# One core, vision tower with shared and routed experts: the routed down projection as three fp16 products, forty slot tiles written out, expert splits divided anew

### Which function is being tuned?

```python
def _swiglu_all(x, gw, uw, dw):
    g = jnp.einsum('th,eih->tei', x, gw)
    u = jnp.einsum('th,eih->tei', x, uw)
    h = jax.nn.silu(g) * u
    return jnp.einsum('tei,ehi->teh', h, dw)
...
    B, S, H = hidden_states.shape
    T = B * S
    x = hidden_states.reshape(T, H)
    router_logits = x @ gate_w.T
    scores = jax.nn.softmax(router_logits, axis=-1)
    _, topk_idx = jax.lax.top_k(scores, TOP_K)
    topk_w = jnp.take_along_axis(scores, topk_idx, axis=-1)
    topk_w = topk_w / (topk_w.sum(axis=-1, keepdims=True) + 1e-08)
...
    routed_all = _swiglu_all(x, routed_gate, routed_up, routed_down)
    routed_out = jnp.einsum('teh,te->th', routed_all, combine)
    shared_all = _swiglu_all(x, shared_gate, shared_up, shared_down)
    shared_out = shared_all.sum(axis=1) / NS
    out = (shared_out + routed_out).reshape(B, S, H)
...
h = h + _L0_ffn_ref(_layernorm(h, axis=-1), ...)
```

### What was edited?

The down weights of the routed experts are scaled by a factor, which is found from their norms in the kernel (squares on ScalarE, one product on TensorE, a short chain on VectorE). They are then kept as a high and a low fp16 part; ScalarE scales them and makes the high part, VectorE the low one, six experts of eight ahead of the slot tiles and two beside slot tiles 5 to 7. The transposed hidden values are halved the same way, the high part by ScalarE, the low one by VectorE. For each of the six chunks TensorE now takes one fp16 product of 384 columns (high hidden values with both parts of the weights) and one of 192 columns (low hidden values with the high part). The output goes to a bank of the tile's own gate and up products, as a sum of high terms and a sum of low terms, which VectorE adds in two instructions. The scales are taken back in the combining weights. TensorE's slot tiles are all written out, with no loop, and the second tile's row transposes move in between the products of the first. More of the gate and up parts are made ahead of the slot tiles, in another order, and six of the sixteen low parts are made by GpSimd.

```diff
@@ -62,8 +62,9 @@
 NORM = (NS + NE) * D * ROW // P // NORM_PIECES
 COLS = 6
 EARLY_PIECES = NORM_PIECES - 2 * (2 * TRIPLES - WARM)
-SPLIT_FROM = 12
+SPLIT_FROM = 13
 QKV_FROM = TRIPLES + 1
+LOW_UP = 2048.0
 
 
 class Chain:
...
@@ -435,16 +460,27 @@
 
 
 
-        FIRST_SPLIT = 3
-        split_at = {at_: divmod(p, 2) for p, at_ in enumerate([(1, 5), (2, 2), (2, 4), (3, 0), (3, 3), (3, 5)])}
-        assert len(split_at) == 2 * FIRST_SPLIT
-
-        def split_beside(tile):
-
-            e = tile - 1 + FIRST_SPLIT
-            return [(e, 0), (e, 1)] if tile > 0 and e < NE else []
-
-        PEEL = (NE - FIRST_SPLIT + 2) // 2
+        split_at = {(1, 5): 0, (2, 2): 1, (2, 4): 3, (3, 0): 5, (3, 2): 7}
+        high_at = {(2, 2): 2, (2, 5): 4, (3, 1): 6}
+        squares_at = {(1, 1): (0, 1), (1, 2): (2, 3), (1, 3): (4, 5), (1, 4): (6,), (1, 5): (7,)}
+        down_scaled_at = {(2, 3): 0, (2, 4): 1, (3, 0): 2, (3, 2): 3, (3, 3): 4, (3, 4): 5}
+        down_split_at = {(2, 5): 0, (3, 1): 1, (3, 3): 2, (3, 4): 3, (3, 5): 4}
+        high_beside = {1: (8, 9), 2: (10, 11), 3: (12, 13), 4: (14, 15)}
+        low_beside = {1: 8, 2: 9, 3: 11, 4: 13, 5: 15}
+        early_by_pool = (2, 4, 6)
+        low_by_pool = {2: 10, 3: 12, 4: 14}
+        down_scaled_beside = {5: 6, 6: 7}
+        down_beside = {6: 6, 7: 7}
+        PEEL = NE // 2
+
+        def lows_ready(p):
+
+            by_pool = sum(q <= p for q in (*early_by_pool, *low_by_pool.values()))
+            return p + 1 - by_pool, by_pool
+
+        def down_raw(e):
+
+            return dn_raw[:, e] if e < NE - 1 else dn_last[:]
 
         def unit(s, b, c):
             return s * (CLASS_UNIT + 1) + b * FC + c
...
@@ -588,11 +625,27 @@
             pool.wait_ge(s_rows, 16 * (B + 1))
             pool.wait_ge(s_xnp, 2 * NT)
             pool.dma_start(rows_sb[:], c_rows).then_inc(s_ids, 16)
+            pool.dma_start(dn_last[:], ex_dn[NE - 1]).then_inc(s_exdlast, 16)
             for j in range(2):
                 pool.wait_ge(s_tilehot, j + 1)
                 nc.gpsimd.tensor_tensor(tile_hot[:, j], tile_hot[:, j],
                                         rows_sb[:, P:].rearrange("p (t a) -> p t a", a=1).to_broadcast([P, NT, SLOT_TILES]),
                                         ALU.mult).then_inc(s_hot, 1)
+
+            raw_flat = ex_raw[:].rearrange("p e k n -> p (e k n)")
+
+            def first_rows_low(n, e):
+                pool.wait_ge(s_exhigh, 2 * e + 1)
+                pool.wait_ge(s_exlow, lows_ready((3 * e + 1) // 2 - 1)[0])
+                at_, raw = e * SPLIT, raw_flat[:, 2 * e * ROW:(2 * e + 1) * ROW]
+                nc.gpsimd.tensor_scalar(raw, raw, w_up[:], 1.0, ALU.mult, ALU.mult).then_inc(s_exscaled, 1)
+                pool.wait_ge(s_exscaled, n + 1)
+                if n > 0:
+                    pool.wait_ge(s_exlowp, n)
+                nc.gpsimd.tensor_tensor(ex16[:, at_ + ROW:at_ + 2 * ROW], raw, ex16[:, at_:at_ + ROW], ALU.subtract).then_inc(s_exlowp, 1)
+
+            for n, p in enumerate(early_by_pool):
+                first_rows_low(n, p // 2)
 
             def gather_rows(j):
                 nc.gpsimd.indirect_dma_start(
...
@@ -621,6 +674,8 @@
                 if j >= 2:
                     pool.wait_ge(s_xt, j - 1)
                 gather_rows(j)
+                if j - 2 in low_by_pool:
+                    first_rows_low(len(early_by_pool) + [*low_by_pool].index(j - 2), low_by_pool[j - 2] // 2)
                 p = j - SPLIT_FROM
                 if p == 0:
                     pool.wait_ge(s_shw[1], 16 * 4)
...
@@ -845,14 +900,40 @@
 
             def high_part(p):
 
-                e, part = p
+                e, part = divmod(p, 2)
                 if part == 0 and e % (NE // 2) == 0:
                     act.wait_ge(s_exw[2 * e // NE], 16 * 3 * NE // 2)
                 if e + part > 0:
-                    act.wait_ge(s_exlow, (3 * e + 2 * part) // 2)
+                    by_dve, by_pool = lows_ready((3 * e + 2 * part) // 2 - 1)
+                    act.wait_ge(s_exlow, by_dve)
+                    if by_pool > 0:
+                        act.wait_ge(s_exlowp, by_pool)
                 nc.scalar.activation(ex16[:, bass.ds(e * SPLIT + part * (2 * ROW), ROW)], raw_flat[:, bass.ds((2 * e + part) * ROW, ROW)], ACT.Copy,
                                      scale=w_up[:]).then_inc(s_exhigh, 1)
 
+            def down_squares(e):
+
+                if e == 0:
+                    act.wait_ge(s_exd, 16 * (NE - 1))
+                elif e == NE - 1:
+                    act.wait_ge(s_exdlast, 16)
+                if e > 0:
+                    act.wait_ge(s_dnsq, e)
+                nc.scalar.activation(dn16[:, 0].rearrange("p c a d -> p (c a d)")[:, 0:FC * D], down_raw(e).rearrange("p c d -> p (c d)"), ACT.Square,
+                                     accum_out=dn_norms[:, e:e + 1]).then_inc(s_dnsq, 1)
+
+            def down_high(e):
+
+                act.wait_ge(s_dnscaled, e + 1)
+                if e > 0:
+                    act.wait_ge(s_dnlow, e)
+                nc.scalar.activation(dn16[:, e, :, 0], down_raw(e), ACT.Copy, scale=1.0 / LOW_UP).then_inc(s_dnhigh, 1)
+
+            def down_scaled(e):
+
+                if e == 0:
+                    act.wait_ge(s_dnup, 2)
+                nc.scalar.activation(down_raw(e), down_raw(e), ACT.Copy, scale=dn_up[:]).then_inc(s_dnscaled, 1)
 
             for c in range(2):
                 silu_chunk(unit(0, 0, c), c, sh_h)
...
@@ -871,7 +952,15 @@
                 for c in range(FC):
                     if (b, c) in split_at:
                         high_part(split_at[b, c])
+                    if (b, c) in high_at:
+                        high_part(high_at[b, c])
                     silu_chunk(unit(0, b, c), c, sh_h)
+                    if (b, c) in down_split_at:
+                        down_high(down_split_at[b, c])
+                    if (b, c) in down_scaled_at:
+                        down_scaled(down_scaled_at[b, c])
+                    for e in squares_at.get((b, c), ()):
+                        down_squares(e)
             silu_class(CLASS_UNIT, sh_h)
 
             def silu(j, n):
@@ -881,19 +970,27 @@
 
             def hidden_columns(j, n):
                 act.wait_ge(s_ht, j + 1)
-                nc.scalar.copy(hid_t[n][:], ps[:, 6:8, :].rearrange("p a n -> p (a n)")[:, 0:FF].rearrange("p (c n) -> p c n", c=FC)).then_inc(s_hte, 1)
-
+                nc.scalar.activation(hid_t[n][:, 0].rearrange("p c n -> p (c n)"), ps[:, 6:8, :].rearrange("p a n -> p (a n)")[:, 0:FF], ACT.Copy,
+                                     scale=1.0 / LOW_UP).then_inc(s_hth, 1)
+
+            def beside_tile(tile):
+                for p in high_beside.get(tile, ()):
+                    high_part(p)
+                if tile in down_beside:
+                    down_high(down_beside[tile])
+                if tile in down_scaled_beside:
+                    down_scaled(down_scaled_beside[tile])
+
+            down_high(5)
             silu(0, 0)
             hidden_columns(0, 0)
             silu(1, 1)
-            for p in split_beside(1):
-                high_part(p)
+            beside_tile(1)
             for i in range(1, PEEL):
                 for n in range(2):
                     hidden_columns(2 * i + n - 1, 1 - n)
                     silu(2 * i + n, n)
-                    for p in split_beside(2 * i + n):
-                        high_part(p)
+                    beside_tile(2 * i + n)
             with act.Fori(PEEL, SLOT_TILES // 2) as i:
                 for n in range(2):
                     hidden_columns(2 * i + n - 1, 1 - n)
...
@@ -1331,15 +1428,34 @@
 
             def low_part(p):
 
-                e, part = p
+                e, part = divmod(p, 2)
                 dve.wait_ge(s_exhigh, 2 * e + part + 1)
                 if e > 0 and part == 0:
-                    dve.wait_ge(s_exlow, (3 * e + 1) // 2)
+                    dve.wait_ge(s_exlow, lows_ready((3 * e + 1) // 2 - 1)[0])
                 rows = slice(part * TAIL, P)
                 high = ex16[rows, bass.ds(e * SPLIT + part * (2 * ROW), ROW)]
                 nc.vector.scalar_tensor_tensor(out=ex16[rows, bass.ds(e * SPLIT + ROW + part * ROW, ROW)],
                                                in0=raw_flat[rows, bass.ds((2 * e + part) * ROW, ROW)], scalar=w_up[rows], in1=high,
                                                op0=ALU.mult, op1=ALU.subtract).then_inc(s_exlow, 1)
+
+            def down_scales():
+
+                dve.wait_ge(s_dnsum, 1)
+                scales(ps[:, 7, 0:NE], dn_root, dn_up, dn_down, 1.0, s_dnup)
+                dve.wait_ge(s_dnup, 1)
+                nc.vector.tensor_scalar(dn_up[:], dn_up[:], LOW_UP, None, ALU.mult).then_inc(s_dnup, 1)
+                link(nc.vector.tensor_scalar(hid_up[:], w_up[:], 2.0 ** -31, None, ALU.mult))
+                link(nc.vector.tensor_scalar(out_down[:], gu_down[:], 2.0 ** 27, None, ALU.mult))
```

(147 more changed lines are left out.)

### Where does the old version spend its time?

The page is one execution under the profiler, slowest core; times in us unless marked ns, Lnnn a source line. Parts: engine busy times, 40 slices in busy tenths (PEclk is TensorE's granted clock), DMA queues, the critical chain, the costliest instruction groups (busy, mean ns, idle before and its releaser), DMA issues.

```text
span 830.7 us, 14493 instructions
## 1 busy us (share of the span) xinstructions
PE 774.3 (93%) x5373; PEld 603.0 (73%) x5374; DVE 532.7 (64%) x994; ACT 410.8 (49%) x542; POOL 116.0 (14%) x140
## 2 busy tenths in 40 slices
PE   1999999999999789989999999999999999998998
PEld 1998999999999536767666667667667667665666
DVE  4689999999999788887297459533333333313333
ACT  2888988797888555532523337322222222221111
POOL 0000000000000001133301111145111111027500
PEclk9999999999999979999999999999999999998999
DMA  9382011212010120412994001141111111113200
GB/s 364 101 249 64 32 63 32 65 33 64 32 63 32 50 56 1 181 72 70 288 237 97 13 24 34 50 134 33 44 33 33 44 33 33 32 34 96 71 19 20
DMA packets 25751, 62.85 MB, mean 76 GB/s; under 512 B 4556, under 2 KB 13024, under 8 KB 25584
## 3 DMA queue, kind: packets, MB, share of 16 engines
q1 hardware_dynamic: 21056, 46.43, 19.0%
q0 software_dynamic: 4224, 10.58, 4.6%
q10 hardware_dynamic: 432, 5.31, 1.6%
HBM read 54.69 MB, written 7.61 MB: 75 GB/s over the span
## 4 chain that ended last, share of the span: by engine, by line
PE 56%; DVE 24%; ACT 11%; issue 6%; DMA 2%; POOL 1%; SPq 0%; DVEq 0%; POOLq 0%; ACTq 0%
PE ps L1801 16%; PE ps L1814 9%; PE ps L1658 9%; PE ps L1679 6%; DVE split L948 5%; ACT split L670 4%; PE ps L1494 4%; ACT feat L661 4%; PE ps L1808 3%; DVE feat L941 3%; PE ps L1614 3%; ACT feat L660 2%; DVE turns L940 2%; DVE feat L944 2%; PE ps L1558 2%
## 5 line engine op out<-in xcount | busy, mean ns | idle before, releaser
L1801 PE MATMUL ps<-ex,sx_t 128*128 x600 | 142.5, 379 | 4.1 <-issue 2.9
L1511 PE MATMUL ps<-w,split 128*128 (+1 forms) x1536 | 130.3, 246 | 9.6 <-DVE split L948 9.6
L1511 PEld LDWEIGHTS ps<-w,split 128*128 128x128 f16 x1536 | 126.1, 98 | 14.5 <-issue 11.0
L1494 PE MATMUL ps<-w_tok_sb,feat 128*128 (+1 forms) x704 | 119.7, 331 | 17.8 <-ACT feat L661 17.5
L1494 PEld LDWEIGHTS ps<-w_tok_sb,feat 128*128 128x128 f32 x704 | 116.1, 193 | 17.6 <-issue 17.6
L1658 PE MATMUL ps<-x,sh 128*128 128x512 f16 (+2 forms) x600 | 119.6, 344 | 0.7 <-POOL x L585 0.7
L1801 PEld LDWEIGHTS ps<-ex,sx_t 128*128 128x128 f16 x600 | 58.6, 98 | 61.8 <-issue 9.0
L1408 DVE TENSOR_SCALAR sx_t<-ps 128x256 f16<-128x256 f32 x40 | 17.0, 425 | 133.6 <-PE ps L1794 133.3
L837 ACT ACTIVATE sh_h<-ps,gu_down 128x512 f32<-128x512 f32 x48 | 33.0, 687 | 123.6 <-PE ps L1658 123.6
L1658 PEld LDWEIGHTS ps<-x,sh 128*128 128x128 f16 x600 | 50.2, 99 | 51.5 <-issue 6.0
L884 ACT COPY hid_t<-ps 128x768 f32<-128x768 f32 x40 | 32.0, 799 | 111.2 <-PE ps L1808 110.8
(11 more groups left out here) (226 smaller groups left out, 941.5 us busy)
## 6 DMA issues: line engine op xcount, KB each, us to landing
stage<-gu SPq DMA_DIRECT2D x36, 320.0 KB, 3.1
ex_raw<-gu SPq DMA_DIRECT2D x8, 768.0 KB, 22.0
ex_raw<-gu SPq DMA_DIRECT2D x16, 384.0 KB, 24.0
ex_dn_sb<-ex_dn SPq DMA_DIRECT2D x8, 576.0 KB, 8.1
x_sb<-x_t SPq DMA_DIRECT2D x8, 512.0 KB, 10.8
w_tok_sb<-w_tok ACTq DMA_DIRECT2D x1, 4032.0 KB, 17.3
slots_y<-sy SPq DMA_DIRECT2D x40, 96.0 KB, 1.6
rows_x<-xn POOLq DMA_DIRECT2D x4, 512.0 KB, 3.6
```

The costliest lines, as they stand in the source:

```text
L1494: ins = mm(ps[:, j, 0:D], feat[slot_][:, which, j * P:(j + 1) * P], flat[:, bass.ds((3 * t + i) * 2 * D + which * D, D)], start=first and ...
L1511: ins = mm(ps[:, j, D:2 * D], split[i - 1][:, low, which, j * P:(j + 1) * P], weights(w_low, which), start=False, stop=last and which == 1 ...
L1801: ins = mm(ps[:, 3 * n + q, :], sx_t[n][:, x, k], ex16[:, bass.ds(e * SPLIT + at_, PIECE)], start=m == 0, stop=m == 4)
```

### What were the times without the change?

| what | value |
|---|---|
| three timed runs, median | 829.63 us |
| the profiled execution's own time | 832.63 us |
| its span in the trace | 830.7 us |
| mean granted TensorE clock | 0.982 |
| TensorE (PE) busy | 774.3 us, 93% |
| VectorE (DVE) busy | 532.7 us, 64% |
| ScalarE (ACT) busy | 410.8 us, 49% |
| GpSimd (POOL) busy | 116.0 us, 14% |
| gate and up matmuls of the slot tiles, L1801, 600 | 142.5 us |
| down matmuls of the slot tiles, L1814, 480 records for 240 products | 84.7 us |

### What was expected?

Slot tiles were taken as bound by TensorE before, by VectorE's output instructions after. 829.6 us less 5 for written-out code, less 7 for shorter tiles, plus 1 for waits gave about 818 us, range 806 to 831.

### Did it help?

Run time stayed within half a per cent, down by 0.35%.

The kernel after takes 823.74 us (median of 20 runs, 820.23 to 826.78). The kernel before, run beside it, takes 825.88 us (median of 20 runs); the three runs known at the time of the forecast had a median of 829.63 us, 3.75 us above that. The ratio is 0.9965, with a 95% interval of 0.9952 to 0.9979: some 3 us (the two medians alone differ by 2.14 us). The forecast was 818 us against 829.63, a gain of 1.4%, so the measured gain is a quarter of it; the time itself lies inside the range of 806 to 831 us. A few executions ran far longer (two of thirteen of the kernel before, 1150.39 and 1151.82 us, and two of four with less work on ScalarE, 987.18 and 4419.34 us), and they are left out of what follows.

What follows compares the result with a forecast made beforehand.

Steps and rivals of the forecast that it cites:

- 7 for shorter slot tiles: Slot tiles: each held to about 5.9 us, 0.18 us under 6.08, saving 7 us in all 40.
- 1 us of waits beside the first shared expert: Beside the first shared expert: squares, scalings and halves of down weights load ScalarE nearly without a gap; 1 us allowed.
- The slot tiles, 12 us expected: Slot tiles: 5 us off from written-out code and 7 us off from tiles held to about 5.9 us.
- The loop, 0.34 us from each of fifteen passes: Slot tiles: written-out code drops the 0.34 us by which a pass's closing tile is longer, about 5 us in all.
- TensorE's down projection, 1.46 us forecast: Each slot tile: 6 times 576 columns take 1.46 us against some 1.95; unhindered 20 us over 40 tiles, under half expected.
- VectorE as the limit of a tile, 5.9 us forecast: Slot tiles: hidden transposes wait for VectorE's two dependent output instructions, so VectorE replaces TensorE as limit, about 5.9 us.
- The reference time: Whole kernel before the change: 829.6 us, the level from which the forecast's gains were subtracted.
- The way to a slower kernel: Slot tiles: low hidden half 0.7 us late, tiles 6.6 us, kernel about 845 us; slower by over 2% given 0.07.

### Why was the prediction wrong?

The forecast was 829.6 us, less 5 for the loop and 7 for shorter slot tiles, plus 1 for waits beside the first shared expert, given as about 818 us (the sum is 818.6): a gain of 1.4%. The kernel after took 823.74 us against 825.88, a gain of 0.35% by the ratio, and by the profiles 2.96 us outside the stage up to the last router logits, which single profiles don't settle. The main cause of this small outcome is the six low parts given to GpSimd: their scaling and subtraction and VectorE's instructions that read two operands from SBUF block each other, and TensorE waits behind them. With GpSimd writing zeros in their place, and reading nothing, the kernel took 814.24 us, 9.5 less; with GpSimd kept busy as long, 4.83 us a part, by writes alone it took 815.42 us. Those runs make no such low part at all. With the six made by VectorE the kernel took 823.06 us, as waits for a fuller VectorE came in place of the blocking; so the sharing as such gained nothing and lost nothing that can be told from noise.

- **The failed step: 1 us of waits beside the first shared expert.** That stage grew by 6.16 us, from 72.06 to 78.22. The prediction allowed 1 us for the load on ScalarE and never mentioned GpSimd's new part. With ScalarE relieved of some 15 us of squares and scalings the stage still took 76.40 us, with a wait of 2.17 us; without GpSimd's reads it took 72.91 us, 0.85 us above before. So the allowance fits the load on ScalarE and VectorE as the change divides it, and 5.3 us came from the term left out: a VectorE low part of 1.82 us took 4.47, TensorE waited for 2.83 us, and its clock then stood at half speed for most of 7 us, which cost about as much again (2.65 us). On VectorE, at the places tried, that work was hardly cheaper: the stage took 76.39 us.
- **The slot tiles, 12 us expected, 8.95 measured.** Waits for VectorE of 0.80, 1.44 and 1.49 us came in tiles 3 to 5, where its low parts of 1.82 us took 2.90, 3.60 and 3.60 us beside GpSimd. Without GpSimd's reads the slot tiles took 239.96 us, 12.56 under before: the 12 us of the sum were there, as long as nobody makes those low parts.
- **The loop, 0.34 us from each of fifteen passes.** Before, every second tile of the loop was longer, 6.42 us against 6.08; in the written-out code every late tile takes 5.87 us and none shows the longer gap, as forecast.
- **TensorE's down projection, 1.46 us forecast.** It took 1.47 us.
- **VectorE as the limit of a tile, 5.9 us forecast.** A tile took 5.87 us, with TensorE idle for 0.26 us ahead of the transposes of the hidden values, until VectorE's second output instruction had ended. With the output taken in one copy a tile took 5.58 us and the kernel 813.93 us: 0.29 us of the 0.49 us that TensorE saved in each down projection were lost to this second instruction. This cost was in the forecast. It hangs on where the code waits: ahead of the transposes, though the output lies in a bank that only the ten products behind them write over. No run moved the wait.
- **The reference time.** The three runs at hand had a median of 829.63 us, twenty runs had 825.88. That is 3.75 us of the forecast's level, none of its difference.
- **The way to a slower kernel,** the low half of the hidden values coming late in all 40 tiles, did not come: it was late only in tiles 3 to 5, and in the last tile, where the wait went from 0.97 to 1.98 us.

The Trainium skill, page "SBUF — State Buffer", section "Who interferes with whom", says that a VectorE instruction with two SBUF inputs contends with a GpSimd instruction that reads SBUF, not with one that only writes, and that one side then blocks for the whole of the other's instruction. The traces agree with both halves: VectorE's low part of 1.82 us became 4.47 beside a subtraction, where it ends, to within about 0.2 us, as if it had begun when the subtraction ended, and it stayed at 1.82 under writes of zeros that filled the same time. By that rule the sharing had to be priced as work on one engine where the two overlap.

### What carries over to other kernels?

Before giving elementwise work to GpSimd, look at what VectorE does at that time: where both read SBUF, and VectorE with two operands, their times add, and here a VectorE instruction of 1.82 us, ahead of something that TensorE needed, became one of 4.47. Measure the same work on VectorE too: here the kernel took 823.06 us that way and 823.74 us with the sharing. When TensorE is made faster in a steady loop, follow the buffer that it frees or waits for through every instruction of the other engines, and count dependent instructions: one more of 0.36 us took more than half of that gain here. A wait of a few microseconds can be paid twice where TensorE's clock falls behind it: here 2.65 us of wait brought 2.65 us of slower matmuls.

### What did the runs show of the hardware?

- A record's length holds the blocked time. The same VectorE instruction, 64 partitions by 1536, has 1.82, 2.90, 3.60 and 4.47 us in the trace of the kernel after, and GpSimd's subtraction 3.10, 4.25, 4.49 and 4.50 us. Busy time in a profile is then no measure of work.
- Which side starts first did not settle which waits. In the kernel after a VectorE low part started at 511.20 us, while a gather ran on GpSimd (510.57 to 511.60 us), and ended only 1.82 us after 512.98; GpSimd's scaling, started later, at 511.63, took its usual 1.55 us.
- GpSimd's gather instruction was blocked too. It took 0.95 us in the steady tiles; started 0.6 us before the end of a VectorE low part it took 1.41 us (three times, with GpSimd writing zeros), and started 1.46 to 1.55 us before that end it took 2.36 to 2.45 us (three times, with one output copy).
- Even a VectorE instruction over 34 columns with one SBUF tensor and a scalar from SBUF, the scaling of the combining weights, took 1.72 us beside GpSimd's subtraction (446.70 to 449.80 us), 0.31 us beside GpSimd's writes of zeros, and 0.24 us with GpSimd idle. It began at 448.12 and ended with the subtraction. It cost the span nothing that the trace shows.
- The clock fell behind some waits and not behind others. After 2.83 us of waiting TensorE's granted clock was 0.50 over the next 3 us and 0.63 over the 4.3 us behind them; after 2.97 us, in the run with the low parts on VectorE, ten matmuls of the next chunk took 3.91 us in place of 2.32; after 2.17 us, in the run with less work on ScalarE, eight down records took 2.87 us in place of 1.46. Behind a wait of 1.17 us (beside the first shared expert) the next ten matmuls took 2.32 us, as at full clock. The length of the wait alone does not decide: behind the wait of 1.98 us in the last slot tile the ten matmuls after the down products took 2.32 us in the kernel after, but 3.15 us in the run with the low parts on VectorE and 3.63 us in the run with less work on ScalarE.
